# A state-space mixer ahead of attention: its y factors move to PSUM, and GpSimd computes both coefficient products

**Trace summary.** The page is one execution under the profiler, slowest core; times in us unless marked ns, Lnnn a source line. Parts: engine busy times, 40 slices in busy tenths (PEclk is TensorE's granted clock), DMA queues, the critical chain, the costliest instruction groups (busy, mean ns, idle before and its releaser), DMA issues.

```text
span 1212.5 us, 21773 instructions
## 1 busy us (share of the span) xinstructions
PE 1094.0 (90%) x7616; PEld 590.0 (49%) x7616; DVE 778.2 (64%) x1451; ACT 445.5 (37%) x729; POOL 467.6 (39%) x401
## 2 busy tenths in 40 slices
PE   0577397999999999999999999999999967999998
PEld 0465344545555455555545455454545534544554
DVE  8999576655748566574855657585574757655553
ACT  5233154525435253443625435362543522101100
POOL 2767201625436263453626435272543533000000
PEclk9988789999999999999999999999999977999999
DMA  2355365234251423424143252423424173221221
GB/s 93 123 185 191 124 179 137 41 93 84 61 120 26 106 48 84 94 60 109 31 101 61 74 112 42 106 36 96 78 62 106 27 201 122 79 103 71 104 104 52
DMA packets 171229, 112.95 MB, mean 93 GB/s; under 512 B 131008, under 2 KB 157760, under 8 KB 171200
## 3 DMA queue, kind: packets, MB, share of 16 engines
q1 hardware_dynamic: 171200, 112.58, 35.7%
HBM read 49.36 MB, written 29.10 MB: 65 GB/s over the span
## 4 chain that ended last, share of the span: by engine, by line
PE 46%; DVE 16%; SPq 12%; DMA 10%; issue 7%; POOL 3%; ACT 2%; DVEq 0%; ACTq 0%; POOLq 0%
PE bank L407 34%; SPq L280 10%; DMA s_work<-h_scratch 6%; DMA s_work<-in_qwords 4%; DVE s_work L1045 3%; PE bank L398 3%; POOL s_work L1253 3%; PE bank L461 2%; PE bank L476 2%; PE bank L385 2%; ACT s_work L717 2%; PE bank L386 2%; DVE s_work L926 2%; DVE s_weights L894 1%; DVE s_work L910 1%
## 5 line engine op out<-in xcount | busy, mean ns | idle before, releaser
L407 PE MATMUL bank<-s_weights,s_work 128*128 128x512 f16 x3840 | 867.2, 381 | 8.7 <-DVE s_work L926 5.3
L407 PEld LDWEIGHTS bank<-s_weights,s_work 128*128 128x128 f16 x3840 | 370.9, 98 | 430.2 <-DVE s_work L1065 8.7
L1253 POOL TENSOR_TENSOR s_work<-s_work 128x512 f32<-128x512 f32 x232 | 297.7, 1283 | 162.5 <-ACT s_work L717 146.5
L717 ACT ACTIVATE s_work<-s_work 128x512 f32<-128x512 uint16 x248 | 171.6, 717 | 69.1 <-DVE s_work L1045 37.2
L1257 POOL TENSOR_TENSOR s_work<-s_work 128x512 f32<-128x512 f32 x64 | 66.8, 1044 | 308.9 <-DVE s_work L989 308.9
L680 ACT ACTIVATE s_work<-bank 128x512 f16<-128x512 f32 x160 | 85.8, 586 | 175.0 <-PE bank L398 175.0
L926 DVE SCALAR_TENSOR_TENSOR s_work<-bank,s_work 128x512 f16<-128x512 f32 x160 | 102.7, 681 | 40.0 <-ACT s_work L680 39.8
L699 ACT ACTIVATE s_work<-s_work 128x512 f32<-128x512 f32 x64 | 40.1, 627 | 225.3 <-POOL s_work L1257 225.3
L1065 DVE SCALAR_TENSOR_TENSOR s_work<-bank,s_work 128x512 f32<-128x512 f32 x32 | 22.0, 686 | 129.3 <-DMA s_work<-h_scratch 127.5
L385 PE MATMUL bank<-s_work 128*128 128x256 f32 x128 | 47.8, 461 | 63.1 <-DVE s_work L917 61.7
L398 PE MATMUL bank<-s_ident,s_work 128*128 128x128 f32 x640 | 86.3, 280 | 14.1 <-DVE s_work L944 14.1
(11 more groups left out here) (90 smaller groups left out, 910.1 us busy)
## 6 DMA issues: line engine op xcount, KB each, us to landing
s_work<-h_scratch SPq DMA_DIRECT2D x48, 512.0 KB, 4.4
s_work<-s_work SPq DMA_DIRECT2D x384, 64.0 KB, 2.1
s_work<-in_w_t SPq DMA_DIRECT2D x32, 512.0 KB, 4.1
h_scratch<-s_work SPq DMA_DIRECT2D x32, 512.0 KB, 3.4
s_work<-s_work SPq DMA_DIRECT2D x128, 66.0 KB
out_h<-s_work SPq DMA_DIRECT2D x16, 512.0 KB, 2.9
wf_scratch<-s_work SPq DMA_DIRECT2D x15, 256.0 KB, 3.0
s_weights<-wf_scratch SPq DMA_DIRECT2D x4, 960.0 KB, 12.9
```

Of the source, the lines that this page charges most:

```text
L407: last = nc.tensor.matmul(bank[:, :], x[:, xp, k], w(k, wp, half), start=(k == 0 and n == 0), stop=(k == KT - 1 and n == 2))
L717: nc.scalar.activation(dq_term[:, v % 2] if v else dq_w, dq_mask[:, v % 4], ACT.Copy, scale=dq_lut[:, v:v + 1]).then_inc(S["dq_termed"], 1)
L1253: Gp.tensor_tensor(dq_w, dq_w, dq_term[:, v % 2], ALU.add).then_inc(S["dq_sum"], 1)
```

**Timings so far.**

| | before |
|---|---|
| time, median of 3 runs | 1215.8 us (1214.75 to 1215.98) |
| profiled execution | 1214.23 us, span 1212.5 us |
| busy: PE, DVE, ACT, POOL | 1094.0, 778.2, 445.5, 467.6 us |
| first product of chunk 0 on DVE (L910) starts | 32.2 us |
| last matmul of the mixer (L386) ends | 136.0 us |
| DVE busy in 60 to 90 us | 29.52 of 30 us |
| TensorE busy in 60 to 90 us, granted clock | 23.34 of 30 us, 0.84 |
| DMA in 60 to 90 us | busy share 0.52, 176 GB/s |
| mixer matmul, mean of one (L385, L386) | 461, 444 ns; 4 of each a chunk |
| GpSimd's products of a chunk, mean (L1227, L1232) | 1858, 2311 ns |
| largest waits in 36 to 140 us | ACT for PE 75.2 us; PE for DVE L917 61.7 us |

**Task.**

```python
# 1 mixer: K[h, l] = 2 Re( sum_n Cc[h, n] * exp(dtA[h, n] * l) ),  l = 0..1023
A = exp(A_abslog + 1j * A_phase);  dtA = log(A)         # (64 h, 64 n)
Cc = (x[..., 0] + 1j * x[..., 1]) * (A - 1) / dtA        # x: (32 images, 64 h, 64 n, 2)
h = 2.0 * einsum('chn,hnl->chl', Cc, exp(dtA[:, :, None] * arange(1024))).real   # (32, 64, 1024)
# 2 causal attention, 32 heads of 32, wq wk wv wo (1024 x 1024), on 64 tokens an image
h = h + attention(layernorm(h))
# 3 product with a dense weight read from 4-bit codes and a table of 16 values a row
h = h + ffn(layernorm(h))
```

**Modification.** The factors y1 and y2 are multiplied by their powers into four PSUM banks (banks 4 to 7, 32 of the 64 h each), and no longer in place in SBUF. VectorE makes both q1 and q2, each with one factor from SBUF (x) and one from PSUM (y). GpSimd makes both products of w, and waits once a chunk, for the matmuls of chunk n-2. In the table's stage VectorE also takes over the product that gives the powers' logarithms and the scaling of x1, x2, both GpSimd's before. VectorE's loop over the groups of four chunks is written out, since a chunk's bank depends on its number.

```diff
--- before.py
+++ after.py
@@ -187,7 +187,7 @@
         out_bank = banks[7]
 
         S = {n: sem(n) for n in (
-            "const_loaded ab_loaded c_loaded_0 c_loaded_1 c_loaded_2 c_loaded_3 w_loaded_0 w_loaded_1 w_loaded_2 w_loaded_3 table_step turns_ready table_sin logs_ready powers_ready table_ready x_ready gp_ready "
+            "const_loaded ab_loaded c_loaded_0 c_loaded_1 c_loaded_2 c_loaded_3 w_loaded_0 w_loaded_1 w_loaded_2 w_loaded_3 table_step turns_ready table_sin logs_ready powers_ready table_ready gp_ready "
             "q1_ready q2_ready w_mult wt_mult w_ready mixed h0_copied h0_stored_0 h0_stored_1 w_hi w_lo "
             "h_loaded dq_masked dq_termed dq_sum ln_step var_ready rstd_ready xn_ready xt_pe xt_hi xt_lo "
             "q_pe q_scaled q_rotated qt_pe qt_hi qt_lo q_stacked k_pe k_scaled k_rotated kt_pe kt_hi kt_lo k_stacked "
@@ -214,6 +214,10 @@
 
             nc.vector.wait_ge(s, count)
             nc.vector.tensor_copy(carrier[0:1, 1:2], carrier[0:1, 0:1])
+
+        def y_of(name, half):
+
+            return banks[4 + 2 * (name == "y2") + half][:, :].rearrange("p (t n) -> p t n", n=L4)
 
         def col(name):
             s, n = COLS[name]
@@ -663,8 +667,7 @@
                         act.wait_ge(S["mixed"], 2 * n + b + 1)
                         if first and k < 2:
                             if b == 0:
-                                act.wait_ge(S["table_ready"], 3)
-                                act.wait_ge(S["x_ready"], 1)
+                                act.wait_ge(S["table_ready"], 7)
                         else:
                             act.wait_ge(S[f"h0_stored_{par}"], 16 * (2 * g + k // 2))
                         nc.scalar.activation(h0_stage[:, par, 2 * b:2 * b + 2].rearrange("p h l -> p (h l)"),
@@ -830,12 +833,14 @@
             dve.wait_ge(S["ab_loaded"], 48)
             ph_k, u_turn = g_t1, g_t2
 
+            full = [P, T, JM]
+            V.tensor_tensor(powers, abslog.unsqueeze(2).broadcast_to(full), mults_s.unsqueeze(1).broadcast_to(full),
+                            ALU.mult).then_inc(S["logs_ready"], 1)
             st.link(V.tensor_scalar(ph_k, phase, 1.0 / TWO_PI, MAGIC, ALU.mult, ALU.add))
             st.link(V.tensor_scalar(ph_k, ph_k, MAGIC, None, ALU.subtract))
             st.link(V.scalar_tensor_tensor(phase, ph_k, -TWO_PI, phase, ALU.mult, ALU.add))
             st.link(V.tensor_scalar(u_turn, phase, 1.0 / TWO_PI, None, ALU.mult))
 
-            full = [P, T, JM]
             st.link(V.tensor_tensor(turns, u_turn.unsqueeze(2).broadcast_to(full), mults_s.unsqueeze(1).broadcast_to(full), ALU.mult))
             st.link(V.tensor_scalar(turns_abs, turns, MAGIC, MAGIC, ALU.add, ALU.subtract))
             V.tensor_tensor(turns, turns, turns_abs, ALU.subtract).then_inc(S["turns_ready"], 1)
@@ -883,11 +888,15 @@
             st.link(V.tensor_tensor(gp2, p2, gr4, ALU.mult))
             st.link(V.tensor_tensor(gp_t, p1, gi4, ALU.mult))
             V.tensor_tensor(gp2, gp2, gp_t, ALU.subtract).then_inc(S["gp_ready"], 1)
+            dve.wait_ge(S["table_sin"], 9)
+            times_powers(COLS["x1"][0], L3, XC)
             dve.wait_ge(S["table_sin"], 13)
-            times_powers(COLS["y1"][0], L4, YC)
+            for name in ("y1", "y2"):
+                for half in range(2):
+                    hs = slice(half * T // 2, (half + 1) * T // 2)
+                    V.tensor_tensor(y_of(name, half), table[:, hs, col(name)], powers[:, hs, YC], ALU.mult).then_inc(S["table_ready"], 1)
             dve.wait_ge(S["gp_ready"], 1)
-            dve.wait_ge(S["table_ready"], 3)
-            dve.wait_ge(S["x_ready"], 1)
+            dve.wait_ge(S["table_ready"], 7)
 
             def piece_lo(m, slot):
                 dve.wait_ge(S["w_hi"], m + 1)
@@ -905,20 +914,17 @@
                     sq, sw = [P, HC, L3, L4], [P, HC, L1, IMAGES]
                     if not (first and k < 2):
                         dve.wait_ge(S["mixed"], 2 * (n - 1))
-                    dve.wait_ge(S[f"c_loaded_{k}"], 16 * (g + 1))
-                    w4 = w_pow[:, par].rearrange("p h (a b) -> p h a b", b=IMAGES)
-                    V.tensor_tensor(w4, c_in[:, k, :, 0].unsqueeze(2).broadcast_to(sw), gp1[:, hs].unsqueeze(3).broadcast_to(sw),
-                                    ALU.mult).then_inc(S["w_mult"], 1)
-                    V.tensor_tensor(q1_pow[:, par].rearrange("p h (a b) -> p h a b", b=L4),
-                                    table[:, hs, col("x1")].unsqueeze(3).broadcast_to(sq),
-                                    table[:, hs, col("y1")].unsqueeze(2).broadcast_to(sq), ALU.mult).then_inc(S["q1_ready"], 1)
+                    half, ys = n // (CHUNKS // 2), slice(n * HC % (T // 2), n * HC % (T // 2) + HC)
+                    for name, q, ready in (("1", q1_pow, "q1_ready"), ("2", q2_pow, "q2_ready")):
+                        V.tensor_tensor(q[:, par].rearrange("p h (a b) -> p h a b", b=L4),
+                                        table[:, hs, col("x" + name)].unsqueeze(3).broadcast_to(sq),
+                                        y_of("y" + name, half)[:, ys].unsqueeze(2).broadcast_to(sq), ALU.mult).then_inc(S[ready], 1)
+                    dve.wait_ge(S["w_mult"], n + 1)
                     dve.wait_ge(S["wt_mult"], n + 1)
-                    dve.wait_ge(S["w_mult"], n + 1)
                     V.tensor_tensor(w_pow[:, par], w_pow[:, par], w_tmp[:, par], ALU.add).then_inc(S["w_ready"], 1)
                     piece_lo(n, k)
-            four_chunks(0, True)
-            with dve.Fori(1, CHUNKS // STAGES) as g:
-                four_chunks(g)
+            for g in range(CHUNKS // STAGES):
+                four_chunks(g, g == 0)
 
             def lo8(dst, b0, b1, ready, done, count, scale):
                 for b, bank in enumerate((b0, b1)):
@@ -1202,36 +1208,21 @@
             Gp = nc.gpsimd
 
 
-            full = [P, T, JM]
-            pool.wait_ge(S["ab_loaded"], 48)
-            Gp.tensor_tensor(powers, abslog.unsqueeze(2).broadcast_to(full), mults_s.unsqueeze(1).broadcast_to(full),
-                             ALU.mult).then_inc(S["logs_ready"], 1)
-
-            shape = [P, T, 2, L3]
-            x12 = table[:, :, 0:2 * L3].rearrange("p t (two n) -> p t two n", two=2)
-            pool.wait_ge(S["powers_ready"], 1)
-            pool.wait_ge(S["table_sin"], 9)
-            Gp.tensor_tensor(x12, x12, powers[:, :, XC].unsqueeze(2).broadcast_to(shape), ALU.mult).then_inc(S["x_ready"], 1)
             pool.wait_ge(S["gp_ready"], 1)
-            pool.wait_ge(S["table_ready"], 3)
-            pool.wait_ge(S["x_ready"], 1)
+            pool.wait_ge(S["table_ready"], 7)
 
             def four_chunks(g, first=False):
                 for k in range(STAGES):
                     n, par = STAGES * g + k, k % 2
                     hs = bass.ds(n * HC, HC)
-                    sq, sw = [P, HC, L3, L4], [P, HC, L1, IMAGES]
+                    sw = [P, HC, L1, IMAGES]
                     pool.wait_ge(S[f"c_loaded_{k}"], 16 * (g + 1))
                     if not (first and k < 2):
-                        pool.wait_ge(S["w_ready"], n - 1)
-                    Gp.tensor_tensor(w_tmp[:, par].rearrange("p h (a b) -> p h a b", b=IMAGES),
-                                     c_in[:, k, :, 1].unsqueeze(2).broadcast_to(sw),
-                                     gp2[:, hs].unsqueeze(3).broadcast_to(sw), ALU.mult).then_inc(S["wt_mult"], 1)
-                    if not (first and k < 2):
                         pool.wait_ge(S["mixed"], 2 * (n - 1))
-                    Gp.tensor_tensor(q2_pow[:, par].rearrange("p h (a b) -> p h a b", b=L4),
-                                     table[:, hs, col("x2")].unsqueeze(3).broadcast_to(sq),
-                                     table[:, hs, col("y2")].unsqueeze(2).broadcast_to(sq), ALU.mult).then_inc(S["q2_ready"], 1)
+                    for part, gp, w, done in ((0, gp1, w_pow, "w_mult"), (1, gp2, w_tmp, "wt_mult")):
+                        Gp.tensor_tensor(w[:, par].rearrange("p h (a b) -> p h a b", b=IMAGES),
+                                         c_in[:, k, :, part].unsqueeze(2).broadcast_to(sw),
+                                         gp[:, hs].unsqueeze(3).broadcast_to(sw), ALU.mult).then_inc(S[done], 1)
             four_chunks(0, True)
             with pool.Fori(1, CHUNKS // STAGES) as g:
                 four_chunks(g)
```

**After the run.** New time over old: 0.9724, so faster.

The kernel after takes 1181.57 us (median of 4 runs, 1177.8 to 1184.32) against 1215.28 us before (4 runs): ratio 0.9724, 95% interval 0.9692 to 0.9755, or 33.7 us less.

The account below looks back on a forecast made before the run. The prediction took VectorE to set the mixer's pace, partly through collisions with GpSimd. Chunks falling from 6.5 to 5.2 us give 16 x (6.5 - 5.2) = 21 us: 1215.8 - 21 = 1195 us, between 1186 and 1205 us.

Parts of the forecast that it names:

- The table's stage: Before the chunks: two products move onto VectorE, but collisions with GpSimd end there; counted as 0 to 3 us of gain.
- That all four operations collide with GpSimd's and a PSUM operand ends it: Mixer: VectorE operations reading two SBUF operands exclude GpSimd's; q products reading PSUM take 1.21 us each, free of GpSimd.
- The way to the other side: Mixer: PSUM operand doesn't spare VectorE collisions; 6.7 us a chunk, about 1222 us; chance 0.04 for slower by over 0.2%.
- The row that the prediction leaned on: Profile rows cited for VectorE operations with a PSUM operand keeping to 686 ns for 512 elements although GpSimd works there.
- So about one GpSimd product, 0.9 us, still delays VectorE: 5.2 us a chunk: Mixer: 4.3 us of VectorE work a chunk plus 0.9 us of remaining delay by GpSimd, 5.2 us instead of 6.5.
- The sum: Mixer total of the forecast: 16 x (6.5 - 5.2) = 21 us of gain, so 1215.8 - 21 = 1195 us.
- The attention moves forward as a whole: Attention behind the mixer starts once all chunks are stored, so the whole 21 us gain carries to the kernel's time.

**Why the prediction was right in direction and too small.**

The forecast was 1195 us, between 1186 and 1205 us, a gain of 21 us; the kernel after takes 1181.57 us, 33.7 us less than before.

**The main cause.** In the mixer VectorE set the pace, and a large share of its time was waiting inside its own instructions for GpSimd. A chunk's four operations took 6.40 us on average; undisturbed they take 0.69 + 1.21 + 0.68 + 1.21 = 3.79 us (product of w, q1, sum, weight piece, the shortest in the same trace), so 2.6 us of each chunk was collision. After the change VectorE has more work of its own, 2 x 1.21 + 0.68 + 1.21 = 4.31 us, but takes 4.68 us: 0.4 us of collision. The step from one sum of w to the next fell from 6.22 to 4.42 us. The kernel with the new division of work but y in SBUF took 0.9901 of the time before, with 5.93 - 4.31 = 1.6 us of collision a chunk; with y in PSUM it is 0.9724. So about 22 of the 33.7 us need the PSUM operands.

They do not bring them alone. A PSUM operand spares VectorE the wait only when GpSimd runs under the q products. Where GpSimd still started just ahead of the sum, a step took 5.68 us with y in PSUM, hardly less than the 5.74 us with y in SBUF; where it ran under the q products, the step took 4.00 us. Nine of the 15 steps were of the second kind, and 9 x 1.68 = 15 us of the gain hang on that (an estimate from these steps).

**What else contributed.** The table's stage alone gave ratio 0.9979, 2.5 us. The rest between 0.9979 and 0.9901, about 9 us, comes with handing GpSimd the second small product instead of the large q2. GpSimd's own work a chunk falls by that from 3.1 us (1.04 for 512 elements, 2.05 for 1024) to 2.1 us, and with it what there is to collide with. That this is the reason is argued and not shown, since GpSimd's waits changed in the same step. These parts depend on each other: y1 alone in PSUM, with GpSimd still making q2, gave 0.9923, 9 us.

**That all four operations collide with GpSimd's and a PSUM operand ends it: right.** The plainest rows are collisions of the kernel before, from 74 to 92 us: GpSimd's q2 first, then VectorE's weight piece, which starts 0.18 us later.

```profile
74.65 2.05 POOL L1232 TENSOR_TENSOR s_work<-s_work 128x1024 f32 x1 [2.02 <-PE bank L386]
74.83 2.95 DVE L894 SCALAR_TENSOR_TENSOR s_weights<-s_work,s_weights 128x1024 f32 x1
```

The piece ends at 77.78 us, 1.1 us after GpSimd's end at 76.70: nearly all of its 1.21 us of work was done only once GpSimd was through. The Trainium skill, page "SBUF — State Buffer", section "SBUF: two separate sides", calls the pair of ports that the two engines share "an exclusive lock, not a bandwidth split", taken for a whole instruction by whichever starts first: a GpSimd operation, or one of VectorE's in a two-port mode or, against a GpSimd operation that reads SBUF, with two SBUF inputs. This case agrees: 32 q products with a PSUM operand have a mean of 1211 ns beside GpSimd, against 1486 ns when the same products read y from SBUF. The way to the other side, q products of 2.03 us in spite of PSUM and 1222 us in all, is refuted by the same rows; its own count, 16 x (6.7 - 6.5), would have given about 1219 us. The row that the prediction leaned on was weaker than these: its 686 ns is a mean over 64 attention operations, and of the four from 395 to 440 us only two had GpSimd beside them, for part of their time.

**"So about one GpSimd product, 0.9 us, still delays VectorE: 5.2 us a chunk": the step that failed.** The prediction added this 0.9 us to 4.3 us of VectorE's work, for every chunk. By its own count (from the first product of chunk 0 to the last matmul, by 16) a chunk cost 4.6 us, and from sum to sum 4.42 us. The delay measured 4.68 - 4.31 = 0.37 us a chunk on average. It was no constant: four of the 16 chunks paid for one or two GpSimd products (0.9 or 1.6 to 1.7 us), the other twelve for none. Besides, neighbouring operations overlap a little in the trace, so 4.31 us of work runs in steps of 4.00 us.

Who pays a collision depends on who comes first. In the fifth and sixth chunks GpSimd starts 0.12 us ahead of the sum, and the sum and the piece both wait. From 63 us on it starts behind the start of the piece (by 0.96 and 0.40 us, from 71 us by 0.13 us), so GpSimd waits, VectorE doesn't, and all nine steps take 4.00 us. With GpSimd made to wait for the piece in every chunk, no sum and no piece was delayed (4.15 to 4.8 us a step), which shows that the moment of GpSimd's start made the difference; that kernel took 0.9698 of the time before, not clearly less than 0.9724.

The turn from one rhythm to the other can be read in the trace of the kernel after, though no run tested it. GpSimd is released when TensorE's matmuls of a chunk end:

```profile
59.24 1.06 PE L389 MATMUL bank<-s_work 128*128 128x256 f32 x2
...
62.66 0.60 PE L389 MATMUL bank<-s_work 128*128 128x256 f32 x2
...
63.90 2.20 POOL L1223 TENSOR_TENSOR s_work<-s_work 128x512 f32<-128x512 f32 x2 [4.83 <-PE bank L390]
```

The matmuls began at 52.61 us and GpSimd 3.93 us later, at 56.54, just ahead of the sum. The next began at 58.28 us, which by the same distance would have given 62.21 us, again 0.12 us ahead of the sum at 62.33. But from 59.2 to 62.7 us they ran at half clock (0.85 us a pair instead of 0.43), and GpSimd started at 63.90 us, when VectorE was already in the piece. Each rhythm holds itself: GpSimd starts some 4.06 us behind the end of a sum, and the next sum starts 4.19 us behind it where the piece is delayed, but 3.32 us where it isn't. That a slow stretch of TensorE helped VectorE here was luck, and no reasoning of the prediction covers it.

**The sum.** By the prediction's own count 16 chunks took 103.8 us, 6.5 us each, and now 102.9 - 29.1 = 73.8 us, 4.6 us each: 30.0 us instead of 21. The table's stage, mentioned with 0 to 3 us and then left out of the sum, let the first product start 3.1 us earlier (29.1 instead of 32.2 us). Together 33.1 us. "The attention moves forward as a whole" held to 0.7 us.

**The table's stage.** The reason given (collisions end there) was right, and its rows are the clearest of all. VectorE's operations of 64 elements in the kernel before:

```profile
3.72 4.25 DVE L833 TENSOR_SCALAR s_work<-s_work 128x64 f32<-128x64 f32 x1 [2.74 <-DMA s_work<-in_c_mults]
8.01 0.20 DVE L834 TENSOR_SCALAR s_work<-s_work 128x64 f32<-128x64 f32 x1
...
21.80 4.24 DVE L866 TENSOR_TENSOR s_work<-s_work 128x64 f32<-128x64 f32 x1
```

beside GpSimd's two large products, which went to VectorE in the kernel after:

```profile
3.68 4.24 POOL L1207 TENSOR_TENSOR s_work<-s_work 128x2368 f32<-128x2368 f32 x1 [3.23 <-DMA s_work<-in_c_mults]
21.66 4.29 POOL L1214 TENSOR_TENSOR s_work<-s_work 128x2048 f32<-128x2048 f32 x1 [13.74 <-ACT s_work L627]
```

Operations that take 0.2 to 0.25 us alone lasted 4.2 us each. VectorE does the 2368-element product in 2.63 us and the 2048-element one in 2.29 us, so taking both over cost less than waiting for them.

**TensorE's clock.** The granted clock in the mixer rose from 0.84 to 0.96 (60 to 90 us), and the mixer's matmuls got shorter, 461 to 412 ns. That looks like a cause and is not the main one: with filler matmuls the kernel before ran the mixer at clock 1.00 and took 1.0011 of its time. What the clock is worth in the kernel after was not tested.

**What to carry to other kernels.**

Where VectorE and GpSimd share a stage, compare each VectorE group's mean with the shortest instance of the same shape. The difference is waiting that the busy time hides: here 2.6 of 6.4 us a chunk. Give VectorE's longest two-input operations one operand from PSUM, where banks are free, even if that leaves VectorE with more work; here that was worth more (22 us) than the new division of work (9 us). Then ask at which moment GpSimd is released, since the PSUM operand pays only if GpSimd runs under those operations: here a start just behind that of a VectorE operation cost VectorE nothing, and a start just ahead of it cost 0.9 us for each GpSimd product. A cost that depends on such a moment is forecast as two cases, not as one mean. And take means from a window of one stage.

**What the runs showed of the hardware.**

- A VectorE operation of 64 elements lasted 4.25 us beside a GpSimd product of 4.24 us, and 0.19 us without it; that includes a tensor-scalar operation, with one tensor input, not only those with two.
- The cost goes to the later one: two GpSimd products of 1.04 us took 3.02 us when they came 0.13 us behind the start of a weight piece of 1.21 us, whose length did not change; when they came 0.12 us ahead of the sum, the sum took 1.49 instead of 0.68 us and the piece 2.08 instead of 1.21 us.
- A float32 product written to PSUM by VectorE took 694 ns for 512 elements, the same one written to SBUF 684 ns; 1024 elements with one PSUM input took 1211 ns.
- The mixer's transfers went from 176 to 270 GB/s (60 to 90 us) without holding up VectorE.
